# Moving a score tile's exponentials from SBUF to SBUF instead of through scratch memory

## What was changed

The store to `e_blocks` and the load back are replaced by `move`: four DMAs, each from 256 columns of `e` (all 128 partitions) to 32 partitions of `e_by_keys`. The waits of `exp` change with it. In the three programs of SyncE a `move(n, t)` stands where `move_out(n, t)` stood, and every `move_in` goes.

```diff
-        written, moved = ([count(f"{name}_{k}", 4, 16) for k in range(2)] for name in ("written", "moved"))
+        moved = [count(f"moved_{k}", 4, 64) for k in range(2)]
...
-        e_blocks = nc.dram_tensor("e_blocks", (4, 128 * PIX), F32, kind="Internal").ap()
...
-            def move_out(n, t):
+            def move(n, t):
+
                 sp.wait_ge(*e_ready.after(n, t))
-                sp.dma_start(e_blocks[t % 4].rearrange("(a q m) -> q a m", a=4, q=128),
-                             e[t % 2][:, :].rearrange("q (a m) -> q a m", a=4)).then_inc(written[t % 2].handle, 16)
-
-            def move_in(n, t):
-                sp.wait_ge(*written[t % 2].after(n, t // 2))
-                sp.dma_start(e_by_keys[t % 2][:, :], e_blocks[t % 4].rearrange("(p c) -> p c", p=128)) \
-                  .then_inc(moved[t % 2].handle, 16)
+                if t:
+                    sp.wait_ge(*et_ready.after(n, t - 2))
+                for a in range(4):
+                    sp.dma_start(e_by_keys[t % 2][32 * a:32 * (a + 1), :], e[t % 2][:, a * 256:(a + 1) * 256]) \
+                      .then_inc(moved[t % 2].handle, 16)
...
             def turn_program(it):
                 a, b, c, d = it, it + 1, it + 2, it + 3
-                move_out(a, 0)
-                move_out(a, 1)
-                move_in(a, 0)
-                move_out(a, 2)
-                move_in(a, 1)
...
+                move(a, 0)
+                move(a, 1)
+                move(a, 2)
...
             def exp(n, t):
                 act.wait_ge(*max1_ready.after(n, t))
-                act.wait_ge(*written[t % 2].after(n, t // 2 - 1))
-                act.wait_ge(*et_ready.after(n, t - 2 if t == TILES - 1 or by_pe(n, t + 1) else t - 3))
+                act.wait_ge(*moved[t % 2].after(n, t // 2 - 1))
+                if t == 0:
+                    act.wait_ge(*et_ready.after(n, t - 2))
                 if t % 4 == 0:
                     act.wait_ge(*rec1_ready.after(n - 1, t // 4))
```

More of the change, by code:

```diff
@@ L418, in fill_program @@
                 load_x(2)
[L419 to L431, removed]
+                move(0, 0)
+                move(0, 1)
+                move(0, 2)
+                move(0, 3)
+                move(0, 4)
+                move(0, 5)
+                move(0, 6)
                 load_x(3)
-                move_out(0, 7)
-                move_in(0, 6)
-                move_in(0, 7)
+                move(0, 7)
                 store(0, 0)
@@ L440, in turn_program @@
                 a, b, c, d = it, it + 1, it + 2, it + 3
-                move_out(a, 0)
-                move_out(a, 1)
-                move_in(a, 0)
-                move_out(a, 2)
-                move_in(a, 1)
[L446 to L453, removed]
+                move(a, 0)
+                move(a, 1)
+                move(a, 2)
+                move(a, 3)
+                move(a, 4)
+                move(a, 5)
+                move(a, 6)
                 load_x(d)
-                move_out(a, 7)
-                move_in(a, 6)
-                move_in(a, 7)
+                move(a, 7)
                 store(a, 0)
@@ L461, in drain_program @@
             def drain_program():
[L462 to L475, removed]
@@ L476, in drain_program @@
-                move_in(B - 3, 6)
-                move_in(B - 3, 7)
-                move_out(B - 2, 0)
-                store(B - 3, 0)
[L480 to L487, removed]
-                store(B - 3, 1)
-                move_out(B - 2, 5)
-                move_in(B - 2, 4)
@@ L491, in drain_program @@
[L491 to L496, removed]
-                store(B - 2, 0)
[L498 to L505, removed]
@@ L506, in drain_program @@
-                move_out(B - 1, 5)
-                move_in(B - 1, 4)
-                move_in(B - 1, 5)
+                move(B - 3, 0)
+                move(B - 3, 1)
+                move(B - 3, 2)
+                move(B - 3, 3)
+                move(B - 3, 4)
+                move(B - 3, 5)
+                move(B - 3, 6)
+                move(B - 3, 7)
+                move(B - 2, 0)
+                store(B - 3, 0)
+                move(B - 2, 1)
+                move(B - 2, 2)
+                move(B - 2, 3)
@@ L509, in drain_program @@
+                move(B - 2, 4)
+                store(B - 3, 1)
+                move(B - 2, 5)
+                move(B - 2, 6)
+                move(B - 2, 7)
+                move(B - 1, 0)
+                store(B - 2, 0)
+                move(B - 1, 1)
+                move(B - 1, 2)
+                move(B - 1, 3)
+                move(B - 1, 4)
+                move(B - 1, 5)
                 store(B - 2, 1)
```

## The computation

```python
n = H * W                                   # 1024 pixels, C = 128 channels, 16 images
q = xf @ Wq + bq
k = xf @ Wk + bk
v = xf @ Wv + bv
attn = jnp.einsum('bnc,bmc->bnm', q, k) * scale
attn = jax.nn.softmax(attn, axis=-1)
out = jnp.einsum('bnm,bmc->bnc', attn, v)
out = out @ Wp + bp
return xn + out.reshape(B, H, W, C)
```

## The kernel as it stood

| | |
|---|---|
| time, median of 3 runs | 996.41 us (995.68 to 997.42) |
| span of the profiled execution | 992.4 us |
| TensorE matmul busy | 949.7 us, 96% |
| VectorE busy | 790.2 us, 80% |
| ScalarE busy | 614.0 us, 62% |
| GpSimd busy | 358.9 us, 36% |
| DMA, share of 16 engines | 53.2%, 149.90 MB on the main queue |
| SyncE's queue, one store of `e` | 0.36 us (median), 126 times |
| HBM read and written | 75.82 MB and 74.45 MB |

### Profiler output for the unedited kernel

How to read it: one execution, slowest core, us unless ns; L and a number is a source line. 1 busy time by engine, 2 the same in 40 slices (tenths; PEclk the granted TensorE clock), 3 DMA queues, 4 the chain that set the end, 5 groups by cost and what they waited for, 6 DMA issues and landing times. The chain is left out here.

```text
span 992.4 us, 18592 instructions
## 1 busy us (share of the span) xinstructions
PE 949.7 (96%) x5572; PEld 846.4 (85%) x5572; DVE 790.2 (80%) x1594; ACT 614.0 (62%) x1252; POOL 358.9 (36%) x334
## 2 busy tenths in 40 slices
PE   4978999999999999999999999999999999999977
PEld 4967989888898988989898898989889898988766
DVE  6777977878787887978788787878879787898862
ACT  2576747666575675756667575666757466677432
POOL 4626143351514435152443515244351523431101
PEclk9999999999999999999999999999999999999999
DMA  5101654645466464646646455663746567356663
GB/s 98 23 0 44 192 138 160 183 138 178 113 219 157 140 182 136 185 118 212 169 130 178 135 189 128 201 180 116 190 126 191 137 190 188 119 170 216 189 221 96
DMA packets 170305, 150.71 MB, mean 152 GB/s; under 512 B 71584, under 2 KB 154016, under 8 KB 170272
## 3 DMA queue, kind: packets, MB, share of 16 engines
q1 hardware_dynamic: 169424, 149.90, 53.2%
q10 hardware_dynamic: 848, 0.39, 0.2%
HBM read 75.82 MB, written 74.45 MB: 151 GB/s over the span
## 5 line engine op out<-in xcount | busy, mean ns | idle before, releaser
L689 PE MATMUL work<-et,vv_t 128*128 128x256 f32 x1024 | 233.2, 381 | 0.0
L689 PEld LDWEIGHTS work<-et,vv_t 128*128 128x128 f32 x1024 | 192.1, 190 | 26.2
L1423 POOL TENSOR_TENSOR g_lo<-u,g_hi 128x512 fp32r<-128x512 f32 x60 | 76.4, 1285 | 304.9 <-ACT g_hi L988 304.9
L522 PE MATMUL work<-t_lo,wc_hi 128*128 128x256 f32 x576 | 170.5, 296 | 6.9 <-DVE wc_lo L1671 5.1
L1855 DVE STREAM_TRANSPOSE et<-e_by_keys 128x1024 f32<-128x1024 f32 x126 | 155.7, 1236 | 11.4 <-DMA e_by_keys<-e_blocks 10.4
L524 PE MATMUL work<-t_hi,wc_hi 128*128 128x256 f32 x576 | 163.1, 283 | 0.0
L523 PE MATMUL work<-t_hi,wc_lo 128*128 128x256 f32 x576 | 162.7, 283 | 0.0
L522 PEld LDWEIGHTS work<-t_lo,wc_hi 128*128 128x128 f32 x576 | 110.1, 191 | 8.8 <-issue 7.8
L523 PEld LDWEIGHTS work<-t_hi,wc_lo 128*128 128x128 f32 x576 | 110.2, 191 | 0.7
L524 PEld LDWEIGHTS work<-t_hi,wc_hi 128*128 128x128 f32 x576 | 109.6, 190 | 0.0
L1074 ACT ACTIVATE e<-ps_t,nm 128x1024 f32<-128x1024 f32 x63 | 70.2, 1114 | 47.0 <-DVE et L1855 35.7
(11 more groups left out here) (185 smaller groups left out, 2278.3 us busy)
## 6 DMA issues: line engine op xcount, KB each, us to landing
e_blocks<-e SPq DMA_DIRECT2D x126, 512.0 KB, 3.2
e_by_keys<-e_blocks SPq DMA_DIRECT2D x126, 512.0 KB, 4.5
x_in<-in_x SPq DMA_DIRECT2D x64, 128.0 KB, 5.2
out<-r_tok SPq DMA_DIRECT2D x32, 256.0 KB, 4.0
w_up_t<-in_L_conv_w_up SPq DMA_DIRECT2D x1, 384.0 KB, 4.5
const<-in_const ACTq DMA_DIRECT2D x1, 166.0 KB, 5.3
y<-in_L_conv_w_up ACTq DMA_DIRECT2D x1, 128.0 KB, 5.2
y<-in_L_conv_w_qkv SPq DMA_DIRECT2D x1, 128.0 KB, 4.4
```

Of the source, the lines that this page charges most:

```text
L522: te.matmul(dst, wh, xl, start=first, stop=False)
L689: mm = te.matmul(bank("pv", j, n)[:, 0:256], vv_t[:, kt, :], et[:, kt, pixels_], start=kt == 0, stop=kt == TILES - 1)
L1423: return pool.tensor_tensor(dst, full, hi, ALU.subtract)
```

## A guess before measuring

TensorE was taken to bound the kernel, with changes only in the drain: 996.4 + 3 + 3 - 1 = 1001.4 us. Predicted was 1001.0 us, 8 in 10 between 994.5 and 1008.

## Timing with the edit

The edit cost 1.3% of the run time.

The changed kernel takes 1009.56 us (median of 4 runs, 1008.45 to 1010.78) against 996.91 us before in the same comparison: 12.65 us or 1.3% slower, ratio 1.013 with a 95% interval of 1.0113 to 1.0148. The profiled execution spans 1008.2 us against 992.4.

What follows compares the result with a forecast made beforehand.

Steps and rivals of the forecast that it cites:

- the part that was right: Drain, images 14 and 15: the first exponential waits for the previous image's tile 6 transpose and starts 3.3 us later.
- TensorE loses about 3 us twice: Drain's two image changes: TensorE's scores of tile 2 wait for the delayed first exponential, about 3 us lost each time.
- I count that pair as 1 us less: Drain, mainly image 15: waits for landed pieces against the dropped load back and earlier transposes, net 1 us less.
- The latency: Exponential t waits for all four pieces of tile t-2 landed: 4.5 to 5 us estimated, against 3.2 for a store.
- The credit for the shorter path: Drain: the 4.5 us load back and its place behind the next store go; image 15 transposes 1, 3, 4 come earlier.
- The loop: Steady loop: TensorE is busy 59.86 of 60 us and does not wait for earlier keys, so nothing is gained or lost.
- The rival that the pieces, writing 32 partitions each, land so late that the loop waits too: Loop: slow landing of pieces makes its exponentials wait too, giving much more time; no size or separate chance given.
- The rival for the other side: Drain: later waits swallow both delays and the shorter path takes off 4 us, giving 992 us; faster overall had 0.17.

## Afterwards

### Why the prediction was wrong

The forecast was 1001.0 us with a range of 994.5 to 1008.0; measured were 1009.56 us. The direction was right, the size was not: 4 us were forecast and 12.65 us came.

**The main cause, and the part that was right.** The change makes the first exponential of an image wait for the transpose of tile 6 of the image before, not tile 5. In the drain that transpose stands late in VectorE's order. The prediction read from the trace that the exponential would start 3.3 us later for each of the last two images, and that TensorE's scores of tile 2 stand right behind it. The trace after has TensorE waiting 3.27 and 4.02 us there. That one wait, with the slow stretch behind it, is the main cause of the outcome: put into the kernel before, with scratch memory and everything else as it was, it made 1005.31 us of 996.64, 8.7 us of the 12.65; with it moved, in the drain of the changed kernel, from the first exponential to the first move on the queue, the time was 999.34 us against 996.64.

**The term that was too small: "TensorE loses about 3 us twice".** Each place cost 5.0 us. Behind each wait TensorE's clock is at half for a stretch, its matmuls of 128 x 512 starting 0.43 us apart instead of 0.23. So a stall of 3.3 us is followed by 1.7 us lost in slow work (5.0 less 3.3). With matmuls whose results are never read put into the two waits and nothing else changed, the clock stayed at full behind both, and 1.4 us came back after the first and 1.5 us after the second. "TensorE: Matmul & The Clock Gate" of the Trainium skill, section "What's actually happening", tells of a gate on the array's clock, with a full and a half rate, set by how busy the array has been recently. The trace agrees at these two places: 0.91 and 0.92 in the windows where TensorE stood, and 1.00 where it was kept busy. The two waits were forecast at 3.3 us each and no clock was reckoned with: 6 us instead of 10.

**The term with the wrong sign: "I count that pair as 1 us less".** The pair was the new wait for landed moves against the shorter way to the transposes. The latency was put at 4.5 to 5 us from four issues of 0.36 us, the length of the old store's issue. An issue took 0.60 us, and a move 5.65 us from its first issue to its last landing. That a move must wait for an older tile's transpose was foreseen, but not by how much: it held the moves of tiles 1 and 2 of image 15 for over 4 us each. The exponentials of tiles 2, 3 and 4 of image 15 waited 0.83, 3.41 and 4.29 us for moves to land, and one in the fill 2.97 us. With the wait for the transpose moved to the queue in the drain the kernel was 2.7 us slower than before, where this pair alone had been put at 1 us less. With a third buffer for the exponentials, which loosens this wait alone, the kernel took 1003.95 us: the wait was worth 5.3 us of loss beside the other one, and 3.8 us by itself. The credit for the shorter path was too high: with both waits out of the way, by the moved wait and the third buffer together, the kernel took 995.52 us against 996.64, no difference that can be told.

**The loop.** It was given nothing, and nothing came: over some 655 us of it the lag behind the kernel before stays at 3.3 to 3.4 us. The rival that the pieces, writing 32 partitions each, land so late that the loop waits too, did not come true. The rival for the other side, that later waits of the drain swallow the delays, came true in small: 0.9 us of 16.6 was given back at the end.

What the runs give for the sum: 8.4 us for the wait for the transpose with its slow stretches, 3.8 us for the landed moves, 1.6 us for the two meeting in one drain, and -1.1 us for the rest: 12.7 us. These are differences of the same few medians, so that they add up is no proof of its own, and the last two are within the noise of the runs.

### What to carry to other kernels

When a transfer is replaced, read what its waits stood for: here leaving out the copy was worth nothing and one wait moved by one tile, in front of a hand-made drain order, cost most of the loss. A wait belongs with the instruction that overwrites the buffer, here the move on the queue; put ahead of the producer it delays work that doesn't touch that buffer. Two stalls of TensorE, 3.3 and 3.5 us longer than before, cost 5.0 us each here, so reckon such a stall as anything from its own length, as one of 3.42 us went without a slow stretch, to half as much again. And before making a transfer's landing a producer's wait, see what the transfer itself waits for: scratch memory had taken the tiles in while `e_by_keys` was still in use, and a third buffer for the exponentials did the same.

### What the runs showed of the hardware

An issue of a transfer of 128 KB from SBUF to SBUF held the queue for 0.60 us (median of 504), longer than the 0.36 us for the store of 512 KB to scratch memory. Landing took 3.5 us for 128 KB against 3.2 us for those 512 KB, so a quarter of the size with SBUF at both ends landed no sooner. The two differ in destination as well as in size, and what the cutting alone did was not tried. Other transfers did gain when scratch memory went: the output stores landed in 2.3 us instead of 4.0, the input loads in 4.3 instead of 5.2. No gain of time came of it that can be measured: without the two waits the kernel took 995.52 us against 996.64.

The half clock did not follow every wait of that length. TensorE stood 3.27 us at one place and was slow behind it. In the kernel with the wait moved into the queue it stood 3.42 us for `a_all` (at 964.31 us), and the clock of that window is 1.00:

```profile
960.00:980.00 20.00, 14.23 (x72) 11.45 (x70) 9.38 (x14) 6.58 (x13) 1.26 (x1) 1.00 0.62 98
```

At the same place the kernel before stood 3.41 us, and the clock of its window from 960 us is 0.91. What tells them apart was not tried.
